# Three sublayers of a decoder written anew by groups of four batches: linear attention, quantised product, gelu product

## The chip, the cores and the metric

One core of a Trainium2 chip runs the whole decoder as one program. The metric is the device time of one execution in microseconds (us). Engines: TensorE (PE, its weight loads PEld), VectorE (DVE), ScalarE (ACT), GpSimd (POOL) and SyncE (SP), which issues the transfers.

## The reference

Twelve sublayers in a row, each `x = layernorm(x + f(x))`, over 16 batches of 128 rows and 128 features, in fp32. Three of them matter here.

```python
# sublayer 1: linear attention (x against ctx, 16 heads of 8)
q = elu1(x @ Wq + bq); k = elu1(ctx @ Wk + bk); v = ctx @ Wv + bv     # elu1(z) = z+1 if z>0 else exp(z)
q = q / norm of q; k = k / norm of k; masked rows of k are 0
out = (q @ (k.T @ v), head by head) @ Wo + bo
# sublayer 2: quantised product
y = x * rsqrt(mean(x*x) + 1e-6); s = 127 / max(|y|)
y = y + (clip(round(y * s), -128, 127) / s - y);  out = y @ (w_int8 * scale) + bias
# sublayer 11: gelu product
h = gelu(x @ w1 + b1)                                                # 128 -> 512
out = h @ w2 + b2
```

The norm of q is taken over the 128 rows of a batch for each feature, that of k over the 8 features of each head.

## The kernel before

X (128 rows in the partitions, 16 batches of 128 features) stays in SBUF, with XT its transpose and CT that of ctx. Each sublayer is a function; inside it stand one or more blocks, and all engines are through with a block before the next begins. Within a block each engine has its own list of instructions, in the order written, and waits by semaphores only. SyncE loads the next sublayer's weights in a sublayer's opening. The order of the work is written out by hand; there is no planner.

`Opening` (L191) starts each sublayer. VectorE makes mean and variance from the statistics that the sublayer before noted (`note_stats`, L184), ScalarE the root (L281); VectorE then normalises three of each four batches (L241) and GpSimd the fourth (L253). `turn` (L262) is TensorE's transposes into one PSUM bank per group of four batches (L270), `move` (L283) ScalarE's copy of a bank to XT (L288), `ready` the wait for a moved group, `rows` the wait for a normalised one, `loaded` that for the weights.

`linear_attention` (L940) has three blocks. The first projects batch by batch (L980, L981) in two alternating banks, and VectorE adds the biases (L989 to L991). The second works on whole tensors of 2048 columns on VectorE (L1003 to L1027), with one Exp and two Sqrt on ScalarE. The third is a loop of 8 turns over 2 batches: GpSimd copies K (L1047), TensorE multiplies K by V (L1055), VectorE masks and scales (L1078), TensorE multiplies with Q (L1058), ScalarE copies (L1069), TensorE multiplies with Wo (L1062), VectorE adds bias and X (L329, L331) and notes statistics (L188).

`quantised_ffn` (L1088): one block; VectorE does the whole quantising on 2048 columns (L1121 to L1154), then TensorE transposes (L1178) and multiplies (L1183), and VectorE adds (L1158, L1161).

`gelu_ffn` (L2458): all 16 transposes, then for each group of four batches four products of 512 columns (L2491), four Gelu (L2512), sixteen products of 128 columns (L2498), two additions (L2520, L2524) and statistics. TensorE waits for all four Gelu before the sixteen products:

```python
for c in range(C):
    pe.wait_ge(gelued.sem, gelued.at(0, C * t + c))
```

`head_attention` (L334) and `wide_attention` (L693) are not changed; a few of their instructions serve as measures: L592, an activation of 128 columns out of PSUM; L856, the same with a sum along the row, followed by the read of the sum; L654, a tensor_scalar of VectorE over 8 columns in SBUF; L528 and L551, tensor_tensor of GpSimd in SBUF. L169 is ScalarE's copy in the setup.

## Time and profile before

| what | value |
|---|---|
| runs | 2016.55, 2016.52, 2006.29 us; median 2016.52 |
| the profiled execution | 1999.46 us, span 1997.7 us |
| mean granted TensorE clock | 0.872 of full speed |
| busy: PE, PEld, DVE, ACT, POOL | 1489.2, 1077.9, 1240.3, 774.2, 421.0 us |
| instructions | 34568 |

A row of the timeline has its start and length in us from the span's start, the engine, the line of the program and the operation, what it writes and reads, and in brackets how long the engine had been idle and who released it. The clock is given as a share of full speed: 1.0 is 2.4 GHz, 0.5 is 1.2 GHz. An fp32 product shows as two matmul instructions, a transpose as one. An entry such as `all_X` is a tile.

### The profile page before, as it was taken

The numbers are of one execution on the slowest core, as the hardware profiler recorded it, in microseconds if no ns is written. First come the engines' busy times: TensorE is split into PE (matmuls) and PEld (weight loads), VectorE is DVE, ScalarE is ACT, GpSimd is POOL, SyncE is SP. The second block draws the span as 40 slices with busy tenths as digits, with TensorE's granted clock in tenths as the row PEclk, the third lists the DMA queues.
The fourth block names the chain that finished last, engine by engine and source line by source line (L and its number), as shares of the span: only waits on it lengthen the run. The fifth ranks groups of instructions, "written<-read, shape, count | busy, mean of one in ns | idle before, by whom it ended". The sixth has DMA issues, their size and how long they took to land. (4 is left out here: it accounts for less than half of the span.)

```text
span 1997.7 us, 34568 instructions
## 1 busy us (share of the span) xinstructions
PE 1489.2 (75%) x13107; PEld 1077.9 (54%) x13107; DVE 1240.3 (62%) x2882; ACT 774.2 (39%) x1704; POOL 421.0 (21%) x481
## 2 busy tenths in 40 slices
PE   4895416869989799998699988999999798300016
PEld 2563414436655677776688875566666466200014
DVE  2796574669958555555566655644433488787663
ACT  2782002437642455554355653522222287100003
POOL 1540002444200124444223220000000232100021
PEclk9898556979989899999799998999999999655558
DMA  2000000000010100000300000000000000121100
GB/s 80 2 3 3 0 8 21 1 33 2 2 63 1 43 1 2 1 2 1 127 2 2 1 2 19 1 1 1 1 1 1 23 3 3 49 37 32 34 8 21
DMA packets 29634, 31.83 MB, mean 16 GB/s; under 512 B 5456, under 2 KB 24865, under 8 KB 28833
## 3 DMA queue, kind: packets, MB, share of 16 engines
q1 hardware_dynamic: 29473, 29.66, 5.3%
q8 instruction: 104, 1.70, 0.4%
q14 instruction: 57, 0.47, 0.1%
HBM read 25.45 MB, written 4.19 MB: 15 GB/s over the span
## 5 line engine op out<-in xcount | busy, mean ns | idle before, releaser
L1788 DVE TENSOR_TENSOR sub_hid<-sub_act_g,psum 128x512 f32<-128x512 f32 x160 | 109.6, 686 | 172.3 <-ACT sub_act_g L1763 171.4
L1763 ACT ACTIVATE sub_act_g<-psum 128x512 f32<-128x512 f32 x160 | 95.1, 597 | 294.3 <-PE psum L1723 294.2
L1733 PEld LDWEIGHTS psum<-sub_experts_d,sub_hid 128*128 128x128 f32 x1280 | 165.5, 191 | 76.5 <-issue 61.7
L1733 PE MATMUL psum<-sub_experts_d,sub_hid 128*128 128x128 f32 x1280 | 170.6, 277 | 6.5 <-DVE sub_hid L1788 6.3
L1722 PE MATMUL psum<-all_XT,sub_experts_g 128*128 128x512 f32 x320 | 168.1, 607 | 2.0 <-DVE sub_hid L1788 2.0
L1723 PE MATMUL psum<-all_XT,sub_experts_u 128*128 128x512 f32 x320 | 165.8, 600 | 0.0
L253 POOL TENSOR_SCALAR all_X<-all_X,sub_norm_st 128x128 f32<-128x128 f32 x44 | 37.1, 853 | 599.9 <-DVE sub_norm_st L237 587.4
L2357 PE MATMUL psum<-all_ident,sub_count 16*128 16x16 f32 x1 | 0.3, 285 | 208.8 <-DVEq L2438 208.8
L281 ACT ACTIVATE sub_norm_st<-sub_norm_st,all_eps 128x16 f32<-128x16 f32 x11 | 3.4, 308 | 302.9 <-DVE sub_norm_st L235 302.9
L473 PE MATMUL psum<-all_ident,sub_P 128*128 128x128 f32 x768 | 108.3, 286 | 7.2 <-ACT sub_PT L584 3.6
L2357 PEld LDWEIGHTS psum<-all_ident,sub_count 16*128 16x128 f32 x1 | 0.2, 178 | 209.6 <-DVEq L2438 209.6
L592 ACT ACTIVATE sub_P<-psum,sub_less 128x128 f32<-128x128 f32 x384 | 104.7, 389 | 22.0 <-DVE sub_less L654 22.0
L1723 PEld LDWEIGHTS psum<-all_XT,sub_experts_u 128*128 128x128 f32 x320 | 61.8, 193 | 78.5 <-issue 78.5
L473 PEld LDWEIGHTS psum<-all_ident,sub_P 128*128 128x128 f32 x768 | 87.0, 145 | 28.0 <-issue 25.1
L528 POOL TENSOR_TENSOR sub_vx<-sub_V,sub_own 128x512 f32<-128x512 f32 x48 | 61.1, 1274 | 172.4 <-PE psum L486 172.4
L881 POOL TENSOR_TENSOR sub_P<-sub_P,sub_share 128x1024 f32<-128x1024 f32 x32 | 60.7, 1897 | 157.9 <-DVE sub_share L905 146.0
L856 ACT ACTIVATE sub_P<-psum,sub_less 128x128 f32<-128x128 f32 x256 | 91.1, 417 | 6.9 <-DVE sub_less L891 6.9
L440 PE MATMUL psum<-sub_kx,sub_QT 32*128 32x512 f32 x384 | 58.9, 682 | 29.5 <-DVE sub_P L662 13.3
L648 DVE TENSOR_REDUCE sub_mx<-psum 128x8 f32<-128x1024 f32 x48 | 58.6, 1221 | 25.9 <-PE psum L447 19.0
L847 ACT COPY sub_PT<-psum 128x1024 f32<-128x1024 f32 x32 | 33.1, 1034 | 93.1 <-PE psum L793 93.1
L580 ACT COPY sub_PT<-psum 128x1024 f32<-128x1024 f32 x48 | 48.6, 1012 | 45.8 <-PE psum L473 45.8
L856 ACT ACTIVATION_READ_ACCUMULATOR sub_P<-psum,sub_less 128x1 f32 x256 | 65.6, 256 | 0.0
(481 smaller groups left out, 3584.3 us busy)
## 6 DMA issues: line engine op xcount, KB each, us to landing
sub_experts_g<-in_f_g SPq DMA_DIRECT2D x1, 2048.0 KB
sub_experts_u<-in_f_u SPq DMA_DIRECT2D x1, 2048.0 KB
sub_experts_d<-in_f_d SPq DMA_DIRECT2D x1, 2048.0 KB
dist_scratch<-sub_dist SPq DMA_DIRECT2D x4, 256.0 KB, 2.9
sub_dist_rows<-dist_scratch SPq DMA_DIRECT2D x8, 128.0 KB, 3.4
costs_scratch<-sub_cost_rows SPq DMA_DIRECT2D x8, 128.0 KB, 3.0
sub_here<-costs_scratch SPq DMA_DIRECT2D x8, 128.0 KB, 3.9
sub_gates<-gate_scratch SPq DMA_DIRECT2D x8, 128.0 KB, 2.7
```

The costliest lines, as they stand in the source:

```text
L440: last = mm(m.PS[:, r, :], quarter(QT, r)[:, b, :], quarter(kx, r)[:, b % 2].rearrange("p i s -> p (i s)"), start=True, stop=not causal an ...
L473: last = nc.tensor.transpose(m.PS[:, 4 + j // 4, (j % 4) * S:(j % 4 + 1) * S], P[:, par, (NH // 2 if hi else 0) + j, :], m.ident[:])
L528: pool.tensor_tensor(vx[:, b % 2], V[:, b, :].unsqueeze(1).to_broadcast([128, 4, 128]), own[:], ALU.mult).then_inc(vx_ready.sem, 1)
L592: last = act.activation(P[:, b % 2, NH // 2 + j, :], m.PS[:, 2 + j // 4, (j % 4) * S:(j % 4 + 1) * S], ACT.Exp, bias=less[:, b % 2, j:j + ...
L648: dve.tensor_reduce(mx[:, par, NH // 2:NH], m.PS[:, 2:4, :].rearrange("p a (i s) -> p (a i) s", i=4), AX.X, ALU.max)
L856: last = act.activation(P[:, b % 2, 2 * h + i, j, :], m.PS[:, 2 * h + i, j * S:(j + 1) * S], ACT.Exp, bias=less[:, h, g:g + 1], scale=scal ...
L881: pool.tensor_tensor(probs, probs, share[:, h].unsqueeze(2).to_broadcast([S, 2 * H, S]), ALU.mult).then_inc(divided.sem, 1)
L1722: mm(m.PS[:, 2 * (u % 2), :], wg[:, u, :], x512, start=True, stop=True)
L1723: mm(m.PS[:, 2 * (u % 2) + 1, :], wu[:, u, :], x512, start=True, stop=True).then_inc(made.sem, 1)
L1733: last = mm(m.PS[:, 4 + e % 2, j * 128:(j + 1) * 128], hid[:, e % 2, c, j * 128:(j + 1) * 128], wd[:, chunks * e + c, :], start=(c == 0), ...
L1763: act.activation(act_g[:, n % 2, :], m.PS[:, 2 * (n % 2), :], ACT.Silu).then_inc(silued.sem, 1)
L1788: dve.tensor_tensor(hid[:, e % 2, u % chunks, :], act_g[:, n % 2, :], m.PS[:, 2 * (n % 2) + 1, :], ALU.mult).then_inc(freed.sem, 1)
```

## The change

All three functions work by groups of four batches (512 columns), and each is one block.

- Linear attention makes K transposed, as Q is: products of 512 columns into four banks each for K (from CT, ahead of the opening's transposes) and for Q. The exponential is taken straight from PSUM by ScalarE with the bias in it; VectorE takes min(exp, 1) and then max(z + bias + 1, that) out of PSUM (`take`). Squares and Q's sums go to ScalarE, K's sums by head to TensorE (a product with `headmask`, 16 columns a batch). K is transposed by TensorE and divided out of PSUM (`divide`); the mask of rows is multiplied into the shares. V x K is masked (`mask`), multiplied with Wo (`mix`), scaled by Q's share on ScalarE and then multiplied by Q (`output`), so Q x (KV) x Wo is done from the right. Each group's products stand beside the next group's steps. GpSimd adds the output bias to X ahead of the sums.
- The quantised product has squares, sums and the scaling on ScalarE batch by batch, the extremes taken from X itself on VectorE, the rounding with its scale in one instruction, and a group's products and sums beside the next group's quantising. The bias is a product of one row.
- The gelu product turns two groups, multiplies the first one, turns the other two, and then alternates one product of the next group with four of the group before; two buffers of hidden values, six banks; GpSimd adds the bias to X ahead.

The new lines, cut to their core and moved to the left (those removed are in the listing above):

```diff
 def linear_attention(m, A):
+    G = 4
+    GROUPS = NB // G
+    LATE = (0, 1, 3, 2)
...
+    opening.ready(pool, GROUPS - 1)
+    pool.tensor_tensor(m.X[:], m.X[:], bo[:].unsqueeze(1).to_broadcast([128, NB, D]), ALU.add).then_inc(biased.sem, 1)
...
+    def keys(g):
+        mm(m.PS[:, g, :], wkv[:, 0:128], flat(m.CT, g), start=True, stop=True).then_inc(k_made.sem, 1)
...
+    def sums(g):
+        if g == 0:
+            pe.wait_ge(q_taken.sem, q_taken.at(0, 2))
+        pe.wait_ge(k_squared.sem, k_squared.at(0, g))
+        for b in range(G * g, G * g + G):
+            last = mm(m.PS[:, 6, NH * b:NH * b + NH], square[:, b, :], m.headmask[:], start=True, stop=True)
+        if g == GROUPS - 1:
+            last.then_inc(summed.sem, 1)
...
+    def products(g):
+        pe.wait_ge(k_unit.sem, k_unit.at(0, LATE.index(g)))
+        pe.wait_ge(v_taken.sem, v_taken.at(0, g))
+        for j in range(G):
+            last = mm(m.PS[:, 4 + g, j * 128:(j + 1) * 128], V[:, G * g + j, :], unit[:, G * g + j, :],
+                      start=True, stop=True)
+        last.then_inc(kv_made.sem, 1)
+    def mix(g):
+        pe.wait_ge(kv_masked.sem, kv_masked.at(0, LATE.index(g)))
+        for j in range(G):
+            last = mm(m.PS[:, g, j * 128:(j + 1) * 128], mixed[:, G * g + j, :], wo[:], start=True, stop=True)
+        last.then_inc(mix_made.sem, 1)
+    def output(g):
+        pe.wait_ge(mix_scaled.sem, mix_scaled.at(0, LATE.index(g)))
+        for j in range(G):
+            last = mm(m.PS[:, 4 + g, j * 128:(j + 1) * 128], Q[:, G * g + j, :], gain[:, G * g + j, :],
+                      start=True, stop=True)
+        last.then_inc(y_ready.sem, 1)
+    opening.loaded(pe)
+    for g in range(GROUPS):
+        keys(g)
+    opening.turn(pe, range(GROUPS))
+    for g in range(GROUPS):
+        queries(g)
+    for g in range(GROUPS):
+        values(g)
+    for g in range(GROUPS):
+        sums(g)
+    for g in LATE:
+        turn_keys(g)
+    for i in range(GROUPS + 2):
+        if i < GROUPS:
+            products(LATE[i])
+        if 1 <= i < GROUPS + 1:
+            mix(LATE[i - 1])
+        if i >= 2:
+            output(LATE[i - 2])
...
+    opening.loaded(act)
+    for g in range(GROUPS):
+        act.wait_ge(k_made.sem, k_made.at(0, g))
+        act.activation(flat(ek, g), m.PS[:, g, :], ACT.Exp, bias=bcol[:, 1:2]).then_inc(k_exp.sem, 1)
+    opening.move(act, range(GROUPS))
+    for g in range(GROUPS):
+        act.wait_ge(q_made.sem, q_made.at(0, g))
+        act.activation(flat(eq, g), m.PS[:, 4 + g, :], ACT.Exp, bias=bcol[:, 0:1]).then_inc(q_exp.sem, 1)
+    act.preload_act_table(ACT.Sqrt)
+    for g in range(GROUPS):
+        act.wait_ge(k_taken.sem, k_taken.at(0, g))
+        act.activation(flat(square, g), flat(K, g), ACT.Square).then_inc(k_squared.sem, 1)
+    for g in range(GROUPS):
+        act.wait_ge(q_taken.sem, q_taken.at(0, g))
+        for b in range(G * g, G * g + G):
+            last = act.activation(eq[:, b, :], Q[:, b, :], ACT.Square, accum_out=ssq[:, b:b + 1])
+    act.drain()
+    act.activation(roots[:, NB * NH:], ssq[:], ACT.Sqrt)
+    act.wait_ge(summed.sem, summed.at(0))
+    act.activation(roots[:, 0:NB * NH], m.PS[:, 6, 0:NB * NH], ACT.Sqrt).then_inc(rooted.sem, 1)
+    act.wait_ge(q_share.sem, q_share.at(0))
+    for g in LATE:
+        act.wait_ge(mix_made.sem, mix_made.at(0, LATE.index(g)))
+        for j in range(G):
+            b = G * g + j
+            last = act.activation(gain[:, b, :], m.PS[:, g, j * 128:(j + 1) * 128], ACT.Copy,
+                                  scale=shares[:, NB * NH + b:NB * NH + b + 1])
+        last.then_inc(mix_scaled.sem, 1)
...
+    def take(dst, e, bank, bias, g, exped, taken):
+        dve.wait_ge(exped.sem, exped.at(0, g))
+        dve.tensor_scalar(flat(e, g), flat(e, g), 1.0, None, ALU.min)
+        dve.drain()
+        dve.scalar_tensor_tensor(flat(dst, g), m.PS[:, bank, :], bias, flat(e, g), ALU.add,
+                                 ALU.max).then_inc(taken.sem, 1)
...
+    for g in range(GROUPS):
+        take(K, ek, g, bcol1[:, 1:2], g, k_exp, k_taken)
+    for g in range(GROUPS):
+        take(Q, eq, 4 + g, bcol1[:, 0:1], g, q_exp, q_taken)
...
+    dve.wait_ge(rooted.sem, rooted.at(0))
+    dve.tensor_scalar(roots[:], roots[:], 1e-12, None, ALU.max)
     dve.drain()
+    dve.reciprocal(shares[:], roots[:]).then_inc(q_share.sem, 1)
...
+    for i in range(GROUPS + 1):
+        if i < GROUPS:
+            divide(LATE[i])
+        if i:
+            mask(LATE[i - 1])
+    dve.wait_ge(biased.sem, biased.at(0))
+    for g in LATE:
+        dve.wait_ge(y_ready.sem, y_ready.at(0, LATE.index(g)))
+        dve.tensor_tensor(four(m.X, g), four(m.X, g), block4(4 + g), ALU.add)
+        note_stats(dve, m, range(G * g, G * g + G))
...
 def quantised_ffn(m, A):
+    for g in range(GROUPS):
+        opening.rows(act, g)
+        for b in range(G * g, G * g + G):
+            act.activation(xq[:, b, :], m.X[:, b, :], ACT.Square, accum_out=total[:, b:b + 1])
+    act.drain()
+    act.activation(root, total, ACT.Sqrt, bias=m.eps6, scale=1.0 / D).then_inc(rooted.sem, 1)
+    act.wait_ge(shared.sem, shared.at(0))
+    for g in range(GROUPS):
+        for b in range(G * g, G * g + G):
+            last = act.activation(xn[:, b, :], m.X[:, b, :], ACT.Copy, scale=share[:, b:b + 1])
+        last.then_inc(scaled.sem, 1)
+    for g in range(GROUPS):
+        act.wait_ge(turned.sem, turned.at(0, g))
+        act.copy(four(xqT, g).rearrange("p a c -> p (a c)"), m.PS[:, g, :]).then_inc(moved.sem, 1)
...
+    def output(g):
+        pe.wait_ge(moved.sem, moved.at(0, g))
+        for j in range(G):
+            out = m.PS[:, 4 + g, j * 128:(j + 1) * 128]
+            mm(out, xqT[:, G * g + j, :], w[:], start=True, stop=False)
+            last = mm(out, m.ones[0:1, :], bias[:], start=False, stop=True)
+        last.then_inc(y_ready.sem, 1)
+    opening.loaded(pe)
+    for g in range(GROUPS):
+        pe.wait_ge(quant.sem, quant.at(0, g))
+        for j in range(G):
+            last = nc.tensor.transpose(m.PS[:, g, j * 128:(j + 1) * 128], xq[:, G * g + j, :], m.ident[:])
+        last.then_inc(turned.sem, 1)
+        output(g)
...
+    for g in range(GROUPS):
+        if g == 0:
+            opening.rows(dve, GROUPS - 1)
+        batches = slice(G * g, G * g + G)
+        dve.tensor_reduce(peak[:, 0, batches], four(m.X, g), AX.X, ALU.max)
+        dve.tensor_reduce(peak[:, 1, batches], four(m.X, g), AX.X, ALU.min)
...
+    def quantise(g):
+        batches = range(G * g, G * g + G)
+        dve.wait_ge(scaled.sem, scaled.at(0, g))
+        for b in batches:
+            dve.tensor_scalar(xq[:, b, :], xn[:, b, :], gain[:, b:b + 1], ROUND, ALU.mult, ALU.add)
+        dve.drain()
+        dve.tensor_scalar(four(xq, g), four(xq, g), ROUND, -128.0, ALU.subtract, ALU.max)
+        dve.drain()
+        dve.tensor_scalar(four(xq, g), four(xq, g), 127.0, None, ALU.min)
+        dve.drain()
+        for b in batches:
+            dve.scalar_tensor_tensor(xq[:, b, :], xq[:, b, :], step[:, b:b + 1], xn[:, b, :], ALU.mult, ALU.subtract)
+        dve.drain()
+        dve.tensor_tensor(four(xq, g), four(xq, g), four(xn, g), ALU.add).then_inc(quant.sem, 1)
...
+    def add(g):
         dve.wait_ge(y_ready.sem, y_ready.at(0, g))
+        dve.tensor_tensor(four(m.X, g), four(m.X, g), m.PS[:, 4 + g, :].rearrange("p (a c) -> p a c", a=G), ALU.add)
+        note_stats(dve, m, range(G * g, G * g + G))
+    for g in range(GROUPS):
+        quantise(g)
+        if g:
+            add(g - 1)
+    add(GROUPS - 1)
...
 def gelu_ffn(m, A):
...
+    def up(n):
+        t, c = divmod(n, C)
+        if n >= HELD:
+            pe.wait_ge(gelued.sem, gelued.at(0, n - HELD))
+        mm(m.PS[:, n % HELD, :], w1[:, c, :], m.XT[:, G * t:G * t + G, :].rearrange("p a c -> p (a c)"),
+           start=True, stop=True).then_inc(made.sem, 1)
+    def down(t, j):
+        if j == 0:
+            pe.wait_ge(gelued.sem, gelued.at(0, C * t + C - 1))
+            if t >= 2:
+                pe.wait_ge(added.sem, added.at(0, t - 2))
         for c in range(C):
+            last = mm(m.PS[:, 6 + t % 2, j * 128:(j + 1) * 128], hid[:, t % 2, c, j * 128:(j + 1) * 128], w2[:, c, :],
+                      start=(c == 0), stop=(c == C - 1))
+        if j == G - 1:
+            last.then_inc(y_ready.sem, 1)
+    opening.turn(pe, (0, 1))
+    opening.ready(pe, 0)
+    for c in range(C):
+        up(c)
+    opening.turn(pe, (2, 3))
+    opening.ready(pe, GROUPS - 1)
+    for n in range(C, C * GROUPS):
+        up(n)
+        down(n // C - 1, n % C)
+    for j in range(G):
+        down(GROUPS - 1, j)
...
+    opening.move(act, (0, 1))
+    for n in range(C * GROUPS):
+        t, c = divmod(n, C)
+        if n == C:
+            opening.move(act, (2, 3))
+        act.wait_ge(made.sem, made.at(0, n))
+        if t >= 2:
+            act.wait_ge(y_ready.sem, y_ready.at(0, t - 2))
+        act.activation(hid[:, t % 2, c, :], m.PS[:, n % HELD, :], ACT.Gelu,
+                       bias=b1[:, c:c + 1]).then_inc(gelued.sem, 1)
...
+        dve.tensor_tensor(x4, x4, m.PS[:, 6 + t % 2, :].rearrange("p (a c) -> p a c", a=G),
+                          ALU.add).then_inc(added.sem, 1)
         note_stats(dve, m, range(G * t, G * t + G))
...
```

How the change moves instructions, at three places. Names that begin with `sub_` are tiles of the sublayer, `all_` those of the whole program.

TensorE, linear attention, the products. Before, this is the body of the loop for two batches (`sub_kb` is the copy of K, `sub_kv` the masked product, `sub_oT` Q's product moved):

```order
L1055 MATMUL psum<-sub_V,sub_kb 128x128
L1058 REGISTER_ALU
L1058 MATMUL psum<-sub_Q,sub_kv 128x128
L1058 REGISTER_ALU
L1058 MATMUL psum<-sub_Q,sub_kv 128x128
L1061 REGISTER_ALU
L1062 MATMUL psum<-sub_w_o,sub_oT 128x128 x2
```

Now all 16 batches without a loop:

```order
L1022 MATMUL psum<-all_headmask,sub_square 128x16 x16
L1032 MATMUL psum<-all_ident,sub_K 128x128 x16
L1039 MATMUL psum<-sub_unit,sub_V 128x128 x8
L1046 MATMUL psum<-sub_w_o,sub_mixed 128x128 x4
L1039 MATMUL psum<-sub_unit,sub_V 128x128 x4
L1046 MATMUL psum<-sub_w_o,sub_mixed 128x128 x4
L1052 MATMUL psum<-sub_gain,sub_Q 128x128 x4
L1039 MATMUL psum<-sub_unit,sub_V 128x128 x4
L1046 MATMUL psum<-sub_w_o,sub_mixed 128x128 x4
L1052 MATMUL psum<-sub_gain,sub_Q 128x128 x4
L1046 MATMUL psum<-sub_w_o,sub_mixed 128x128 x4
L1052 MATMUL psum<-sub_gain,sub_Q 128x128 x8
```

Between a group's product and the next one that needs it stands a block of another group.

VectorE, quantised product, from the first scaling to the last group's products. Before:

```order
L1144 TENSOR_TENSOR sub_xq<-sub_xn,sub_st 128x2048
L1146 TENSOR_SCALAR sub_xq<-sub_xq 128x2048
L1148 TENSOR_SCALAR sub_xq<-sub_xq 128x2048
L1150 TENSOR_TENSOR sub_xq<-sub_xq,sub_st 128x2048
L1152 TENSOR_TENSOR sub_xq<-sub_xq,sub_xn 128x2048
L1154 TENSOR_TENSOR sub_xq<-sub_xq,sub_xn 128x2048
L1158 TENSOR_TENSOR sub_xn<-psum,sub_bias 128x512
```

Now, the second of four groups and the first one's addition:

```order
L1266 TENSOR_SCALAR sub_xq<-sub_xn,sub_st 128x128 x4
L1268 TENSOR_SCALAR sub_xq<-sub_xq 128x512
L1270 TENSOR_SCALAR sub_xq<-sub_xq 128x512
L1273 SCALAR_TENSOR_TENSOR sub_xq<-sub_xq,sub_st,sub_xn 128x128 x4
L1275 TENSOR_TENSOR sub_xq<-sub_xq,sub_xn 128x512
L1279 TENSOR_TENSOR all_X<-all_X,psum 128x512
L188 BN_STATS all_bn<-all_X 128x6 x4
```

An addition stands behind the quantising of the next group.

TensorE, gelu product. Before:

```order
L270 MATMUL psum<-all_ident,all_X 128x128 x16
L2491 MATMUL psum<-all_XT,sub_w 128x512 x4
L2498 MATMUL psum<-sub_w,sub_hid 128x128 x16
L2491 MATMUL psum<-all_XT,sub_w 128x512 x4
L2498 MATMUL psum<-sub_w,sub_hid 128x128 x16
```

Now:

```order
L270 MATMUL psum<-all_ident,all_X 128x128 x8
L2595 MATMUL psum<-all_XT,sub_w 128x512 x4
L270 MATMUL psum<-all_ident,all_X 128x128 x8
L2595 MATMUL psum<-all_XT,sub_w 128x512
L2604 MATMUL psum<-sub_w,sub_hid 128x128 x4
L2595 MATMUL psum<-all_XT,sub_w 128x512
L2604 MATMUL psum<-sub_w,sub_hid 128x128 x4
```

Half of the transposes stand behind the first four products, and each product of 512 columns is followed by four of the group before.

## Rows read from the trace of the kernel before

**Rows 1.** The page, section 2: granted TensorE clock in 40 slices of 50 us
```profile
PEclk9898556979989899999799998999999999655558
```

**Rows 2.** Timeline, VectorE, 155 to 300 us: start, length, instruction, [idle before <- releaser]
```profile
161.59 0.19 DVE L227 TENSOR_TENSOR sub_norm_st<-all_bn 128x16 f32<-128x16 f32 x1 [0.30 <-PEq L400]
...
163.37 3.43 DVE L241 TENSOR_SCALAR all_X<-all_X,sub_norm_st 128x128 f32<-128x128 f32 x12
...
185.19 1.22 DVE L1003 TENSOR_SCALAR sub_low<-sub_K 128x2048 f32<-128x2048 f32 x1
...
207.60 1.70 DVE L1024 RECIPROCAL sub_ssk<-sub_ssk 128x256 f32<-128x256 f32 x1
...
253.94 0.19 DVE L227 TENSOR_TENSOR sub_norm_st<-all_bn 128x16 f32<-128x16 f32 x1 [0.30 <-PEq L1041]
...
289.95 0.69 DVE L1158 TENSOR_TENSOR sub_xn<-psum,sub_bias 128x512 f32<-128x512 f32 x1 [4.83 <-PE psum L1183]
...
291.48 0.88 DVE L188 BATCH_NORM_STATS2 all_bn<-all_X 128x6 f32<-128x128 f32 x4
...
299.62 0.19 DVE L227 TENSOR_TENSOR sub_norm_st<-all_bn 128x16 f32<-128x16 f32 x1 [0.30 <-PEq L1108]
```

**Rows 3.** Timeline, all engines, 1935 to 1998 us
```profile
1946.43 0.18 DVE L227 TENSOR_TENSOR sub_norm_st<-all_bn 128x16 f32<-128x16 f32 x1 [0.30 <-PEq L2288]
...
1950.33 0.59 ACT L288 COPY all_XT<-psum 128x512 f32<-128x512 f32 x1 [1.22 <-PE psum L270]
...
1961.83 3.60 PE L2491 MATMUL psum<-all_XT,sub_w 128*128 128x512 f32 x8
...
1966.40 3.81 PE L2498 MATMUL psum<-sub_w,sub_hid 128*128 128x128 f32 x32 [0.98 <-ACT sub_hid L2512]
...
1989.49 0.19 DVE L227 TENSOR_TENSOR last_norm_st<-all_bn 128x16 f32<-128x16 f32 x1 [0.37 <-PEq L2474]
```

**Rows 4.** Windows: length, busy us (count) by engine, clock, DMA share, GB/s
```profile
184.00:212.00 28.00, 0.00 (x0) 0.00 (x0) 22.91 (x16) 5.42 (x4) 0.00 (x0) 0.55 0.00 0
212.00:254.00 42.00, 26.33 (x96) 21.48 (x96) 18.58 (x65) 5.53 (x17) 4.62 (x16) 0.54 0.00 0
254.00:285.00 31.00, 0.00 (x0) 0.00 (x0) 28.82 (x39) 0.61 (x2) 3.34 (x4) 0.50 0.06 12
1946.00:1990.00 44.00, 33.67 (x176) 23.92 (x176) 13.99 (x49) 16.22 (x23) 3.53 (x4) 0.89 0.00 1
351.00:680.00 329.00, 278.68 (x2529) 180.55 (x2528) 243.76 (x498) 150.47 (x296) 91.57 (x76) 0.94 0.07 22
```

**Rows 5.** Waits, 161 to 254 us: total us, times, longest
```profile
DVE sub_tmp L329 <- PE psum L1062: 14.4, 8, 1.9
```

**Rows 6.** Timeline, TensorE, 155 to 310 us
```profile
285.18 3.68 PE L1178 MATMUL psum<-all_ident,sub_xq 128*128 128x128 f32 x16 [33.50 <-DVE sub_xq L1154]
288.65 3.95 PE L1183 MATMUL psum<-sub_w,sub_xqT 128*128 128x128 f32 x32
```

**Rows 7.** Timeline, all engines, 54 to 62 us
```profile
54.24 1.26 POOL L528 TENSOR_TENSOR sub_vx<-sub_V,sub_own 128x512 f32<-128x512 f32 x1
54.43 1.09 DVE L654 TENSOR_SCALAR sub_less<-sub_mx 128x8 f32<-128x8 f32 x1
...
55.46 4.51 POOL L551 TENSOR_TENSOR all_X<-all_X,sub_b_o 128x2048 f32<-128x2048 f32 x1
55.56 2.18 ACT L592 ACTIVATE sub_P<-psum,sub_less 128x128 f32<-128x128 f32 x8 [4.62 <-DVE sub_less L654]
```

**Rows 8.** Timeline, ScalarE, 982 to 996 us
```profile
982.47 0.37 ACT L856 ACTIVATE sub_P<-psum,sub_less 128x128 f32<-128x128 f32 x1 [6.89 <-DVE sub_less L891]
...
987.63 0.45 ACT L856 ACTIVATE sub_P<-psum,sub_less 128x128 f32<-128x128 f32 x1
```

**Rows 9.** Timeline, all engines, 10 to 30 us
```profile
26.70 1.28 ACT L169 ACT_TABLE_LOAD   x1 [26.70 <-PEq L112]
...
27.99 1.31 ACT L169 COPY all_XT<-psum 128x512 f32<-128x512 f32 x2
```

More of the change, by code:

```diff
@@ L953, in linear_attention @@
+        bcol1, keep = sb("b_col1", [128, 2]), sb("keep", [128, NB])
         Q, K, V = (sb(n, [128, NB, 128]) for n in ("Q", "K", "V"))
-        projected, stored = m.named("projected", NB), m.named("stored", NB)
-        opening = Opening(m, ctx, (1, 2, 3, 5))
+        eq, ek = sb("exp_q", [128, NB, 128]), sb("exp_k", [128, NB, 128])
+        square = sb("square", [128, NB, 128])
+        unit, mixed, gain = (sb(n, [128, NB, 128]) for n in ("unit", "mixed", "gain"))
+        ssq, roots, shares = sb("ssq", [128, NB]), sb("roots", [128, NB * NH + NB]), sb("shares", [128, NB * NH + NB])
@@ new lines, in linear_attention, with four, flat, block4 @@
+        summed, rooted, q_share, biased = (m.named(n) for n in ("norm_sums", "norm_roots", "elu_low", "added"))
+        opening = Opening(m, ctx, (4, 5, 6, 7))
+        def four(t, g):
+            return t[:, G * g:G * g + G, :]
+        def flat(t, g):
+            return four(t, g).rearrange("p a c -> p (a c)")
+        def block4(bank):
+            return m.PS[:, bank, :].rearrange("p (a c) -> p a c", a=G)
+        def by_head(t, g):
+            return t[:, G * NH * g:G * NH * g + G * NH].unsqueeze(2).to_broadcast([128, G * NH, 8])
@@ new lines, in linear_attention, with quantised_ffn, sb, four @@
+        m.close(1)
+def quantised_ffn(m, A):
+    nc = m.nc
+    G = 4
+    GROUPS = NB // G
+    with ExitStack() as ctx:
+        def sb(name, shape, dt=F32):
+            return m.sb(ctx, name, shape, dt)
+        w32, w, scale, bias = sb("w32", [128, 128], I32), sb("w", [128, 128]), sb("scale", [128, 1]), sb("bias", [1, 128])
+        yield ([(w32[:], A["f0_w"]), (scale[:], A["f0_scale"].to_broadcast([128, 1])), (bias[:], A["f0_b"].unsqueeze(0))])
+        xn, xq, xqT = sb("xn", [128, NB, D]), sb("xq", [128, NB, D]), sb("xqT", [128, NB, S])
+        st, peak = sb("st", [128, 6, NB]), sb("peak", [128, 2, NB])
+        total, root, share, top, gain, step = (st[:, i, :] for i in range(6))
+        squares, rooted, shared = m.named("rms_sums"), m.named("rms_root"), m.named("scale_used")
+        scaled, quant = m.named("scaled", GROUPS), m.named("quantised", GROUPS)
+        turned, moved, y_ready = m.named("turned", GROUPS), m.named("turned_moved", GROUPS), m.named("y_ready", GROUPS)
+        opening = Opening(m, ctx)
+        def four(t, g):
+            return t[:, G * g:G * g + G, :]
@@ L1140, in _ @@
                 dve.drain()
-                dve.tensor_scalar(st[:, 4, :], st[:, 4, :], 127.0, None, ALU.mult)
+                dve.reciprocal(step, gain)
                 dve.drain()
-                dve.reciprocal(st[:, 5, :], st[:, 4, :])
-                dve.tensor_tensor(xq[:], xn[:], wide(st[:, 4, :]), ALU.mult)
-                dve.drain()
-                dve.tensor_scalar(xq[:], xq[:], ROUND, ROUND, ALU.add, ALU.subtract)
-                dve.drain()
-                dve.tensor_scalar(xq[:], xq[:], -128.0, 127.0, ALU.max, ALU.min)
@@ L1164, in _ @@
-            @block.scalar
-            def _(act):
-                opening.scalar(act)
-                act.wait_ge(squares.sem, squares.at(0))
-                act.activation(st[:, 1, :], st[:, 0, :], ACT.Sqrt, bias=m.eps6, scale=1.0 / D).then_inc(root.sem, 1)
-                for g in range(4):
-                    act.wait_ge(turned.sem, turned.at(0, g))
-                    act.copy(xqT[:, 4 * g:4 * g + 4, :].rearrange("p a c -> p (a c)"), m.PS[:, g, :]).then_inc(moved.sem, 1)
-            @block.tensor
@@ L2461, in gelu_ffn @@
     C, G = 4, 4
+    GROUPS = NB // G
+    HELD = 6
     with ExitStack() as ctx:
```

282 lines of the change are left out of this document (81 added, 201 removed).

## The prediction, made before the changed kernel was run

> **What bounds the kernel now.** The page first: TensorE's granted clock stands at its lower level (5 tenths, 1.2 of 2.4 GHz) in the slices from 200 to 300 us, in which most of the first two rewritten stages lie [rows 1]. Shares over 2 ms say little here, so I cut the span at the first instruction of each opening (L227): linear attention runs from 161.59 to 253.94 (92.35 us), the quantised product to 299.62 (45.68 us), the gelu product from 1946.43 to 1989.49, where the last norm opens (43.06 us) [rows 2, 3]. All three lie on the path that sets the end: stages are blocks, the next one starts when all engines are through, so what a stage loses in length the program loses.
>
> The busy time by stretch [rows 4] shows what limits each. Between 184 and 212 TensorE does nothing and VectorE is busy 22.9 of 28 us with 2048-column steps. Between 212 and 254 nobody is busy: TensorE 26.3, VectorE 18.6 of 42 us; eight turns of two batches, some 5.2 us each, in which the engines wait for one another (VectorE alone waits 14.4 us in eight waits for L1062 [rows 5]). Between 254 and 285 VectorE alone works, 28.8 of 31 us. In the gelu stage TensorE is the bound, 33.7 of 44 us.
>
> **Linear attention, new order, step by step (start 161.59).**
> - Opening to the last normalised batch: 163.37 + 3.43 = 166.8, as before [rows 2]. Three small steps, 0.4: 167.2. The keys' products now stand ahead of the transposes on TensorE. Four of 512 columns cost 3.60 at the upper clock [rows 3], twice that at the lower, so they run from 161.3 to 165 or 168, beside VectorE's norms. The exponentials of K follow the table load and hide too.
> - A take of 512 columns is a minimum in SBUF and a sum-and-maximum out of PSUM. The minimum: 1.22 for 2048 columns, 0.18 for 16 [rows 2], so about 0.18 + 0.26 = 0.44. The other: like the 0.69 of L1158 [rows 2]. With a drain and the usual overlap 1.1 together. Three takes of K end at 170.5.
> - Here GpSimd's new 2048-column addition (X += b_o) starts, once the fourth XT group is moved: the sixteen transposes behind the keys take 3.7 at most [rows 6], a copy 0.6, so between 169 and 171.5; I take 170.5. It lasts 4.51, and where GpSimd's L528 ran from 54.24 to 55.50, VectorE's L654, a tensor_scalar over 8 SBUF columns, took 1.09, to 55.52 [rows 7]: it stood until GpSimd was through. So a take's minimum waits; the PSUM forms don't. Bounds: 0 (no meeting) and 4.5; I take the meeting, as both engines are there at that time: K done at 175.0 + 1.1 = 176.1, Q's four takes at 180.5. Without the meeting the roots would come 1.8 earlier, since ScalarE's squares then set them.
> - ScalarE's squares with sums are 16 pairs. L856 is such a pair; from 982.47 to 987.63 are 15 pitches, 0.34 each [rows 8], 5.5 for 16. The first Q group is there at 177.2, so 182.8. Two roots: 183.6. The headmask sums of TensorE (16 small products, 0.46 each at worst, 7.4) run under it. V's four additions (0.69 each) hide on VectorE.
> - Maximum, reciprocal of 272 columns (1.70 for 256 [rows 2], 1.8), multiplication, drains: 2.9, then the first division, 0.7: 187.2.
> - Then 48 products in 12 blocks of four. Warm, L2498's sixteen take 3.81 [rows 3]: 0.95 a block. Cold, L1178's sixteen single-pass transposes take 3.68 [rows 6], 0.23 each, and a product has two passes: 1.84 a block. TensorE will have idled since about 182; in the quantised stage it began at 285.18 and was through 32 passes in 3.95 soon after [rows 6], so it rises within some 5 us. That makes 11.4 warm, 2.2 for the cold first blocks, 0.9 for waits that the interleaving does not cover: 201.7. Per block VectorE has 1.4 (division, mask) in three blocks, ScalarE four copies of 0.27 (eight in 2.18 [rows 7]), so both are covered by 2.9 of TensorE.
> - Last addition 0.69, four statistics 0.88, hand-overs 0.6: 203.9. **Gain 253.94 - 203.9 = 50.0**, between 41.8 (all blocks cold) and 54.0 (all warm, no meeting). The loop's GpSimd copies of K vanish, and so do the separate K mask (now in the 256 shares) and the second addition.
>
> **Quantised product (from 253.94).** Opening 5.2; weights 0.7; eight reductions of 512 columns, 0.65 each as a quarter of 2.3 and a fixed part, 5.2: 11.1 in. ScalarE's sixteen squares start at 2.7 and end at 8.2, hidden. Seven small steps 1.9: 13.0. Four quantise groups, each 4 x 0.29 (L241's pitch), twice 0.51, 4 x 0.27, 0.69 and drains, 4.2: 16.8 in all. Between them two additions with statistics, 1.6 each (L1158 and L188 [rows 2]): 33.1. The last group's way through TensorE is not hidden: 4 transposes 0.9, copy 0.6, 16 passes at 0.23, hand-overs 0.7: 5.9. The third addition lies beside it. 39.0, last addition and barrier: 40.8. **Gain 4.9**; with a warm clock 6.7. The bias product through one row is unseen here; it lies between nothing and a full product's 0.46, taken full. The narrower bias load and the two column loads are issued a stage ahead; no wait ends on them.
>
> **Gelu product (from 1946.43).** The first XT group was moved at 1950.92 [rows 3], so the first product starts near 1951.1 instead of behind all sixteen transposes. Four cold-to-warm products end at 1956.4; eight transposes and two moves that stand behind four gelus on ScalarE: 1958.7. Then 12 times (0.86 + 0.95) = 21.7, four times 0.95 and 0.4 of waits: 1984.6. One addition instead of two (0.69) and statistics 0.9: 1986.2 against 1989.1. **Gain 2.9**; bounds 2.0 and 3.5. GpSimd's 4.5 us addition ends near 1963, before the first result at 1966.
>
> **Sum:** 50.0 + 4.9 + 2.9 = 57.8. The profiled execution took 1999.46 (span 1997.7), so 1941.7 on its scale. The median shown is 2016.52, 17 us above it, and I count from the median: **1958.7**.
>
> **A rule against it.** A table load was done in 1.28, and a copy started at once behind it (26.70, then 27.99) [rows 9]; so the sum has 1.28 for the new Sqrt load between the exponentials and the squares.
> The Trainium skill (ScalarE: Activation LUTs, section What ACT_TABLE_LOAD costs) adds a flush of about 1.38 us to each switch of table set, 2.66 us in all, by which the estimate of the gain would be up to 1.4 us smaller. The trace does not agree with it there.
>
> **Rivals.**
> 1. *TensorE stays at the lower clock through the regrouped products.* For it: over 212 to 254 it was granted 0.54 although busy 26 us [rows 4]. Against: the new blocks follow one another closely, and in gelu 0.89 was granted. Twelve blocks cost 22 instead of 13.6, gelu gains 2.0: gain 48.5, 1968. The Trainium skill (TensorE: Matmul & The Clock Gate, section HAM oscillation) says that gaps between bursts bring back the slow clock each time; the rows of 212 to 254 agree.
> 2. *It is warm from the first block and the GpSimd meeting costs nothing:* 2.2 + 1.8 + 1.8 + 0.6 more: gain 64.2, 1952.
> 3. *The quantised product gains nothing,* since sixteen small SBUF steps on either engine take a third longer than the PSUM rows: 52.9, 1964.
> 4. *A table load holds ScalarE for twice its row:* gain 56.5, 1960.
> 5. *The change does not overlap what it says.* VectorE works in order, so a mask waiting for a block holds the next division; were nothing beside anything, a group costs about 7.8 (0.7, 1.2, 0.7, 1.2, 1.1, 1.2, 1.7), four 31 instead of 17: gain 44, 1973.
> 6. *Slower.* The clock's falls move. From 351 to 680 TensorE is busy 278.7 us at 0.94 [rows 4]; each us there done at the lower level costs a second one. If the earlier bursts left more than 68 us of this work at the lower level, the end would be over 0.5% later: with 75 us, 2034. Against: that stretch has no wait on the rewritten stages, and the clock follows what TensorE does.
> 7. *No change,* if the stages did not set the end: nothing speaks for it.
>
> **Chances.** Forecast 0.58, rivals 0.15, 0.07, 0.09, 0.03, 0.05, 0.02, 0.01. A measurement of this kernel tells about 0.5% (10 us) from no change. All but the last two are gains of over 10 us: faster 0.97, same 0.01, slower 0.02. The range: the runs of one kernel lie between 1999.5 and 2016.6, so its lower end is a full gain of 60.5 from the low one, 1939; its upper end takes in the cold clock and most of the serial case, 1971.
>
> **What would show it.** The stage from the L227 of linear attention to that of the quantised product should take 42 us (52 if cold or serial), the quantised 41, gelu 40. K's or Q's takes (L1113) should show one instruction of several us beside L998. The squares L1095 should end last before the roots. L1039, L1046 and L1052 should fill TensorE for some 14 us. I am wrong if TensorE idles over a third of that stretch, if another engine's wait ahead of the roots exceeds 5 us, or if stages that the diff does not touch change by over 10 us.

## The result and the profile after

The changed kernel took 1954.11 us (median of 4, 1952.76 to 1955.56) against 2012.93 for the kernel before on the same chip: ratio 0.971, interval 0.968 to 0.974. Run again later it took 1956.28 against 2008.36, ratio 0.974 (0.972 to 0.975). So 58.8 us of gain the first time and 52.1 the second; the kernel before scatters more (2006.29 to 2016.55). The profiled run took 1954.7, its span is 1952.9. The clock row of the page, against [rows 1]:

```profile
PEclk9998669789899899997999998999999899655558
```

Cut at each stage's first L227, as in [rows 2, 3], the spans give this table, in us ("before" and "before again" are two profiles of the same kernel):

| stage | before | before again | after | only linear | only quantised | only gelu |
|---|---|---|---|---|---|---|
| linear attention | 92.34 | 92.48 | 42.34 | 40.78 | 92.46 | 92.47 |
| quantised product | 45.68 | 46.34 | 48.89 | 46.27 | 48.91 | 46.33 |
| gelu product | 43.07 | 42.93 | 38.44 | 42.70 | 42.26 | 37.80 |
| biased cross attention | 159.43 | 165.41 | 165.54 | 164.38 | 163.97 | 166.25 |
| whole span | 1997.7 | 2003.0 | 1952.9 | 1957.1 | 2009.7 | 2000.4 |

Linear attention gave the 50.0 us that the prediction has (TensorE is busy 36.1 us in it instead of 43.9, VectorE 33.1 instead of 57.9); gelu gave 4.6 instead of 2.9; the quantised product lost 3.2 instead of gaining 4.9 (VectorE 31.4 instead of 37.8, but TensorE 27.7 instead of 7.4). Biased cross attention, which the diff does not touch, looks 6 us longer, but is as long in the second profile of the kernel before.

Windows of the changed kernel (length, then busy us and count of PE, PEld, DVE, ACT and POOL, clock, DMA share, GB/s), against [rows 4]: the opening and K, Q and squares, shares and products; then the other two stages:

```profile
162.25:175.00 12.75, 12.74 (x54) 7.75 (x55) 11.71 (x30) 10.47 (x16) 7.89 (x5) 0.87 0.03 7
175.00:187.00 12.00, 8.92 (x47) 8.54 (x46) 7.84 (x14) 7.26 (x38) 0.08 (x1) 0.69 0.00 0
187.00:204.50 17.50, 14.43 (x112) 13.73 (x110) 13.57 (x31) 4.71 (x17) 0.00 (x0) 0.92 0.01 1
204.60:253.50 48.90, 27.66 (x80) 18.84 (x80) 31.38 (x102) 12.51 (x54) 3.33 (x4) 0.52 0.04 8
1906.30:1944.70 38.40, 32.52 (x176) 23.45 (x176) 10.73 (x40) 16.00 (x23) 8.06 (x5) 0.91 0.00 1
```

Timeline of the changed kernel, linear attention, by engine:

```profile
162.25 0.18 DVE L227 TENSOR_TENSOR sub_norm_st<-all_bn 128x16 f32<-128x16 f32 x1 [0.30 <-PEq L400]
...
170.27 0.42 DVE L1113 TENSOR_SCALAR sub_exp_k<-sub_exp_k 128x512 f32<-128x512 f32 x1
170.76 0.75 DVE L1115 SCALAR_TENSOR_TENSOR sub_K<-psum,sub_b_col,sub_exp_k 128x512 f32<-128x512 f32 x1
171.43 3.94 DVE L1113 TENSOR_SCALAR sub_exp_k<-sub_exp_k 128x512 f32<-128x512 f32 x1
...
187.19 0.30 DVE L1132 TENSOR_SCALAR sub_roots<-sub_roots 128x272 f32<-128x272 f32 x1 [3.97 <-ACT sub_roots L1099]
...
190.01 1.29 DVE L1142 TENSOR_TENSOR sub_unit<-psum,sub_shares 128x512 f32<-128x512 f32 x2
...
170.44 4.65 POOL L998 TENSOR_TENSOR all_X<-all_X,sub_b_o 128x2048 f32<-128x2048 f32 x1 [3.07 <-ACT all_XT L288]
...
182.24 0.22 ACT L1097 ACTIVATE sub_roots<-sub_ssq 128x16 f32<-128x16 f32 x1
186.77 0.38 ACT L1099 ACTIVATE sub_roots<-psum 128x256 f32<-128x256 f32 x1 [4.32 <-PE psum L1022]
...
179.72 7.01 PE L1022 MATMUL psum<-all_headmask,sub_square 128*128 128x16 f32 x32 [2.32 <-DVE sub_Q L1115]
186.57 3.45 PE L1032 MATMUL psum<-all_ident,sub_K 128*128 128x128 f32 x16
190.75 2.05 PE L1039 MATMUL psum<-sub_unit,sub_V 128*128 128x128 f32 x16 [0.73 <-DVE sub_unit L1142]
```

The meeting of VectorE and GpSimd is there: one minimum (L1113) took 3.94 us beside the addition L998, its neighbours 0.42, and the sum-and-maximum forms out of PSUM (L1115) kept 0.75. ScalarE's own sums were ready at 182.24. What set the roots was TensorE: its head sums (L1022) waited for Q's third take, whose bank they use, then ran at the lower clock throughout.

The quantised stage:

```profile
220.31 0.69 DVE L1275 TENSOR_TENSOR sub_xq<-sub_xq,sub_xn 128x512 f32<-128x512 f32 x1
...
228.81 0.69 DVE L1279 TENSOR_TENSOR all_X<-all_X,psum 128x512 f32<-128x512 f32 x1 [4.03 <-PE psum L1223]
...
236.39 0.69 DVE L1279 TENSOR_TENSOR all_X<-all_X,psum 128x512 f32<-128x512 f32 x1 [1.83 <-PE psum L1223]
...
251.55 0.69 DVE L1279 TENSOR_TENSOR all_X<-all_X,psum 128x512 f32<-128x512 f32 x1 [5.95 <-PE psum L1223]
...
222.91 0.80 PE L1222 MATMUL psum<-sub_w,sub_xqT 128*128 128x128 f32 x2 [0.68 <-ACT sub_xqT L1212]
223.64 0.79 PE L1223 MATMUL psum<-sub_bias,all_ones 1*128 1x128 f32 x2
224.36 0.80 PE L1222 MATMUL psum<-sub_w,sub_xqT 128*128 128x128 f32 x2
...
223.64 0.50 PEld L1223 LDWEIGHTS psum<-sub_bias,all_ones 1*128 1x128 f32 x2 [0.23 <-issue]
224.36 0.50 PEld L1222 LDWEIGHTS psum<-sub_w,sub_xqT 128*128 128x128 f32 x2 [0.22 <-issue]
```

An fp32 product is two passes, and one starts every 0.72 us, 0.36 a pass, where I took 0.23 from the transposes of [rows 6]. At each change between the product of 128 rows and the one of 1 row the weight load stands still for 0.22 us, and the trace shows nothing that it waits for. A group of 16 passes takes 5.8 us, with transposes, copy and hand-overs 7.6 (L1279 at 228.81 and 236.39); VectorE has 3.8 for a group's steps and 1.6 for its addition. So TensorE sets the pace. VectorE waited for it 14.0 us in four waits, 5.9 at the longest:

```profile
DVE all_X L1279 <- PE psum L1223: 14.0, 4, 5.9
```

### The profile page after: what moved, and what is told of

It reads as the page before. It is cut to its first block and busy times, and to the rows that moved or that the text cites. A ratio compares the mean times of both kernels' runs of the same rounds, so it can differ in the third digit from the quotient of the medians.

```text
span 1952.9 us, 34426 instructions
## 1 busy us (share of the span) xinstructions
PE 1501.4 (77%) x13171; PEld 1084.3 (56%) x13171; DVE 1209.1 (62%) x2842; ACT 790.1 (40%) x1794; POOL 420.4 (22%) x467
## 5 line engine op out<-in xcount | busy, mean ns | idle before, releaser
L847 ACT COPY sub_PT<-psum 128x1024 f32<-128x1024 f32 x32 | 33.1, 1035 | 93.2 <-PE psum L793 93.2
```

## The experiments

Times are medians; each ratio is to the kernel before on the same chip. Stage lengths are cut at L227. The linear stage depends on when the clock falls and rises: six profiles hold this same new code for it (two of the change, only_linear and the three bias runs), and it takes 42.34, 40.83, 40.78, 42.33, 43.52 and 43.52 us. A difference of 2.7 us between two linear stages is thus within what one code shows.

**1. The kernel before again.** Is the longer cross attention an effect of the change, and does the clock make the scatter?

> The kernel before once more, unchanged. Its profiled execution took 1999.5 us while the timed ones lay between 2006.3 and 2016.6, and those of the changed kernel within 3 us. Theory (the spread of the kernel before comes from TensorE's clock in its stretches of sparse products, which the change removed): this profile is longer than 1997.7 by as much as its granted clock is lower, and the extra time lies in stages with TensorE work, most in linear attention and behind it. Rival (the spread has nothing to do with the clock, a chip or a launch effect): the mean clock is 0.872 as before and all stages are longer by the same share.

2007.09 against 2007.81, ratio 1.000 (0.998 to 1.001); cross attention 165.41, granted 0.91 where the first profile was granted 0.94 for its 159.43. The 6 us are the kernel before's own, and no effect of the change; they go with the clock, as the theory has it, but not in linear attention (92.34 and 92.48).

**2 to 4. One stage changed at a time** (the other functions as before).

> The kernel before with linear attention alone written anew. Theory: that stage goes from 92.3 to 42.3 us, the two others stay at 45.7 and 43.1; in time 50 us less than before, minus up to 6 that the stage behind the clustered attention loses to a clock that falls at another moment. Rival (the stages behind don't care): exactly 50.0 less in the profile and no stage behind it changed by over 1 us.

> The kernel before with the quantised product alone written anew. Theory: its stage becomes 48.9 us instead of 45.7, so the kernel is 3 us slower (0.2%, inside the noise of the times, to be read from the stage's length). Rival (its length came from the clock that the new linear attention left behind): 41 to 44 us here.

> The kernel before with the gelu product alone written anew. Theory: its stage takes 38.4 us instead of 43.1, whatever stands ahead of it, 4.6 less; all other stages as before within 1 us, apart from those with clock changes. Rival: the gain was 2.9 and the rest a luckier moment of the clock's rise; then 40 us.

Linear alone: 1964.32, ratio 0.979 (0.977 to 0.981); stage 40.78. Quantised alone: 2011.03, 1.001 (0.999 to 1.002); stage 48.91, cold (at the lower clock) throughout. Gelu alone: 2005.04, 0.999 (0.998 to 1.000); stage 37.80. By its stage the quantised part loses 2.6 to 3.2 us, gelu gains 4.5 to 5.3; neither is to be told from nothing in whole runs.

Linear alone is 43.5 us faster by the medians, 8 less than the 51.6 of its stage. In its profile two untouched stages behind cross attention (106.72 and 370.05 us) are 1.4 longer than in both profiles of the kernel before (105.3 and 368.7), so the rival, that the stages behind don't care, is out. The theory, that up to 6 us are lost there, has about the size; where all of it lies that profile, the fastest of the four runs, does not show.

**5. The change again.**

> The changed kernel once more, beside the same runs of the kernel before as the next three. The stages give 50.0 less, 3.2 more and 4.6 less, together some 51 to 52 us. Theory (the 58.8 us between the two medians was partly spread, since four runs of the kernel before lay high): 51 to 54 us under the kernel before, ratio 0.973 to 0.975. Rival (58.8 is real, 7 us are gained where no stage of the two profiles shows it): ratio 0.971 or less.

1956.28, ratio 0.974 (0.972 to 0.975), 52.1 us: the stages' sum, 50.0 - 3.2 + 4.6 = 51.4. The 58.8 of the first comparison held some scatter of the kernel before. The agreement of the 52.1 with the stages' sum is better than the method: the three single changes add up to 43 us by their medians (43.5 - 3.2 + 2.8), 9 less than together. No run shows where these 9 us lie.

**6 to 8. The bias product.** Four ahead of the four weight products; one of 512 columns ahead of the wait; through all 128 rows, still alternating.

```diff
# bias_ahead, for each group (the loop of `output` goes)
+for j in range(G):
+    mm(m.PS[:, 4 + g, j * 128:(j + 1) * 128], m.ones[0:1, :], bias[:], start=(j == 0), stop=False)
+for j in range(G):
+    last = mm(m.PS[:, 4 + g, j * 128:(j + 1) * 128], xqT[:, G * g + j, :], w[:], start=False, stop=(j == G - 1))
...
# bias_wide, ahead of pe.wait_ge(moved.sem, ...)
+mm(m.PS[:, 4 + g, :].rearrange("p (a c) -> p a c", a=G), m.ones[0:1, :],
+   bias[:].unsqueeze(1).to_broadcast([1, G, 128]), start=True, stop=False)
...
# full_bias: bias loaded to 128 partitions, times 1/128
-last = mm(out, m.ones[0:1, :], bias[:], start=False, stop=True)
+last = mm(out, m.ones[:], bias[:], start=False, stop=True)
```

> The changed kernel, with the four bias products of a group ahead of its four weight products instead of each behind its own (same count, same place). Theory (a pass costs 0.36 us at the lower clock instead of 0.23 because a product over 128 rows and one over 1 row take turns, so no weight load hides under the product before): passes of 0.23 to 0.25, eight products 3.7 instead of 5.8 us, a group's period 5.6 instead of 7.6, and the quantised stage 43 to 44 us instead of 48.9. Rival 1 (a one-row product is slow by itself): weight products at 0.46, bias products still 0.72, 4.8 a group, stage near 46. Rival 2 (accumulating into the same columns is what costs): as this one has accumulation too, but with four products between, it would also be fast, so this run doesn't tell it from the theory.

> The changed kernel, with one bias product of 512 columns for a group, issued ahead of the wait for the moved transposes. Theory: TensorE spends 1.7 us (lower clock) on it while ScalarE copies (the wait was 0.7), then 1.9 on four weight products; group period set by VectorE (5.4 us), so the quantised stage is 40 to 42 us instead of 48.9, 7 to 9 less in time. Rival (the weight products stay at 0.72 each as they accumulate): 2.9 for four, stage 43 to 44.

> The bias product goes through all 128 rows (ones times bias/128) instead of one; it still alternates with the weight product, two passes each. Theory A (in the change a pass costs 0.36 us because the weight load of a product with another number of rows does not go in beside the product ahead of it: 0.22 us of idle weight load at each of the eight changes of a group): with equal rows the pitch falls to 0.23 to 0.26 us a pass, a group of 16 passes takes about 4.1 instead of 5.8 us, the quantised stage 41 to 42 us as with the bias products ahead, the kernel 7 us shorter than the change (about 1946 to 1949). Rival B (it is the accumulation onto the same bank column by a second product, or the change of operands as such): the pitch stays 0.36, the stage 48.5 to 49.5, the kernel 1954 to 1957. Rival C (the small bias load to 128 partitions arrives late): over 50 us.

Ahead: 1945.26, ratio 0.968 (0.967 to 0.970), stage 41.38. Wide: 1948.35, 0.969 (0.967 to 0.971), stage 39.90. Full rows: 1950.23, 0.972 (0.970 to 0.974), stage 38.39. TensorE in the first group, ahead, then full rows:

```profile
222.81 2.07 PE L1221 MATMUL psum<-sub_bias,all_ones 1*128 1x128 f32 x8 [0.68 <-ACT sub_xqT L1212]
224.81 2.08 PE L1223 MATMUL psum<-sub_w,sub_xqT 128*128 128x128 f32 x8
```

```profile
225.57 0.64 PE L1223 MATMUL psum<-sub_bias,all_ones 128*128 128x128 f32 x2
225.99 0.64 PE L1222 MATMUL psum<-sub_w,sub_xqT 128*128 128x128 f32 x2
226.42 0.63 PE L1223 MATMUL psum<-sub_bias,all_ones 128*128 128x128 f32 x2
...
231.19 0.39 PE L1222 MATMUL psum<-sub_w,sub_xqT 128*128 128x128 f32 x2
231.42 0.39 PE L1223 MATMUL psum<-sub_bias,all_ones 128*128 128x128 f32 x2
```

```profile
224.98:228.55 3.57, 3.57 (x16) 3.57 (x17) 1.79 (x5) 0.00 (x0) 0.00 (x0) 0.50 0.00 0
230.20:232.10 1.90, 1.90 (x16) 1.86 (x16) 1.75 (x8) 0.00 (x0) 0.00 (x0) 1.00 0.00 0
```

At the same lower clock a pass starts every 0.25 us when the kinds stand apart, every 0.21 when they alternate with equal rows, and every 0.36 when they alternate with 128 rows and one. The 0.25 is a mean: taken one by one the passes of such a run start every 0.21 us, and each change of the number of rows adds 0.29 once (0.72 = 2 x 0.21 + 0.29; 2.00 = 8 x 0.21 + 0.29). So neither the second product nor its accumulation costs the time: the change of the number of rows does. In the second group of full rows the clock is at its upper level (last fence: 0.50, then 1.00) and a pass costs 0.11; in the change it stays at its lower level from 207 to 278 us. Full rows have the shortest stage, 10.5 us below the change, though not the shortest program; the expectation had 1946 to 1949, and at 0.972 (0.970 to 0.974) the whole run is not told apart from the change at 0.974 (0.972 to 0.975). Its profile, 1946.14 us, is the fastest of its four runs. In it setup and linear attention together were 1.9 us longer than in the change, another untouched stage 2.6 longer and cross attention 2.7 shorter; such shifts are as large as what the three variants' stages differ by. Of the expected stages, that of bias_wide (40 to 42) was met within 0.1, those of the other two came out 1.6 and 2.6 us below what was expected.

**9 and 10. What stands ahead of the roots.**

```diff
# late_pool, GpSimd
 opening.ready(pool, GROUPS - 1)
+pool.wait_ge(q_taken.sem, q_taken.at(0, GROUPS - 1))
 pool.tensor_tensor(m.X[:], m.X[:], bo[:]...)
...
# bank_four: order of late groups (1, 2, 3, 0)
-pe.wait_ge(q_taken.sem, q_taken.at(0, 2))
-    last = mm(m.PS[:, 6, NH * b:NH * b + NH], square[:, b, :], ...)
+pe.wait_ge(q_taken.sem, q_taken.at(0, 0))
+    last = mm(m.PS[:, 4, NH * b:NH * b + NH], square[:, b, :], ...)
...
```

> The changed kernel, with GpSimd's addition of the output bias in linear attention made to wait until VectorE has taken Q. Theory (VectorE's SBUF minimum stood 3.9 us because it shares a port with GpSimd): the fourth minimum takes 0.42, K is taken 3.5 us earlier, Q too, TensorE's head sums start 3.5 earlier (176.2 instead of 179.7) and, with no gap before them, more of them run at the upper clock: stage 42.3 to 36 to 39 us. V's additions, whose source is in PSUM, don't slow beside it (0.62 each). Rival (the long minimum had another cause, or GpSimd's addition only moves its conflict to V's additions or to the last sums): a stage of 42 us, with the 3.9 us now elsewhere.

> The headmask sums go to bank 4, which is free after the first take of Q, instead of bank 6, which is free after the third; the order of the late groups turns with it. GpSimd's addition still meets the fourth take of K. Theory (in the change the 64 passes of these sums start at 179.7 only because of the bank, take 7.0 us at the lower clock, and the roots wait for them 4.3 us on ScalarE): the sums start about 2.3 us earlier, at 177.4 or when the fourth group of K is squared, and the linear stage is 1.5 to 2.5 us shorter (39.8 to 40.8 from 42.3), the kernel 1952 to 1955. If the shorter gap also keeps the clock up, the sums take 3.7 to 5.4 instead of 7.0, ScalarE's Q squares end last (182.2) and the stage is 38 to 39.5. Rival (the sums are not what sets the end, the VectorE's shares or the product phase give it back): 42 to 42.6, kernel 1956.

Late GpSimd: 1951.26, ratio 0.971 (0.969 to 0.973), stage 38.93. Bank four: 1953.08, 0.973 (0.971 to 0.976), stage 39.84. With the late addition (first fence) no take is held (all eight minimums 0.42), and with either edit (second fence: bank four) the sums start right behind the products ahead of them, keep the upper clock for most of the time and take 4 us instead of 7 (5.4 in the change's second profile):

```profile
175.30 4.11 PE L1023 MATMUL psum<-all_headmask,sub_square 128*128 128x16 f32 x32
...
184.21 1.29 DVE L1143 TENSOR_TENSOR sub_unit<-psum,sub_shares 128x512 f32<-128x512 f32 x2
```

```profile
175.24 2.32 PE L1014 MATMUL psum<-sub_w_kv,all_CT 128*128 128x128 f32 x16 [1.71 <-DVE sub_K L1115]
177.56 4.01 PE L1022 MATMUL psum<-all_headmask,sub_square 128*128 128x16 f32 x32
```

From the stage's start to the first division it is 27.8 us in the change (162.25 to 190.01) and 22.9 with the late addition (161.34 to 184.21), 4.9 less; the stage is only 3.4 shorter, as the products behind take 16.1 instead of 14.6. In the six profiles with the change's linear code the first division starts 26.2 to 27.8 us into the stage, with bank four at 23.8: the earlier start lies outside the scatter for both edits. The whole stage does so for the late addition (38.93 against 40.8 to 43.5), and less clearly for bank four (39.84), whose run is not told apart from the change (0.973 against 0.974).

**11 and 12. Together.** Late addition and bank four, with the bias through full rows or with the bias products ahead.

> GpSimd's addition behind all takes, the headmask sums in bank 4, and the bias product through 128 rows, together. Alone they took 3.4, 2.5 and 10.5 us off their stages of the change. Theory (the first two meet in the same place: ScalarE's squares of Q set the roots once neither is in the way, so their gains do not add): linear stage 37.5 to 39 us, quantised 38.4 to 41 (by where the clock rises), gelu 38.4; the kernel 12 to 15 us shorter than the change, 1940 to 1944. Rival (they add): linear 36.4, kernel 1939 or less. Rival (the clock's rise moves and one of the untouched stages pays): over 1946.

> The same, with the four bias products of a group (one row) ahead of its four weight products instead of bias products through 128 rows. Theory (only two changes of the number of rows are left in a group, but a pass takes 0.25 us at the lower clock against 0.21 with equal rows): quantised stage 40 to 41.5, 1 to 3 us longer than with full rows, the kernel 1942 to 1946. Rival (grouping is as good as equal rows): within 1 us of it.

1944.82, ratio 0.969 (0.967 to 0.972), stages 39.68 and 40.12; and 1944.77, 0.969 (0.966 to 0.971), stages 39.65 and 41.68. The linear edits do not add: the stage is no shorter than with the late addition alone, above the 37.5 to 39 expected. The addition, moved behind the takes, now holds the small step ahead of the shares, 1.04 us instead of 0.30, until the addition ends at 183.52:

```profile
178.97 4.55 POOL L999 TENSOR_TENSOR all_X<-all_X,sub_b_o 128x2048 f32<-128x2048 f32 x1 [10.13 <-DVE sub_Q L1116]
...
182.64 1.04 DVE L1133 TENSOR_SCALAR sub_roots<-sub_roots 128x272 f32<-128x272 f32 x1 [1.46 <-ACT sub_roots L1100]
```

The first division still starts 22.5 us into the stage, 0.4 earlier than with the late addition alone, but from there to the stage's end it takes 17.2 us, with 0.81 granted from the first product on. The quantised stage is 1.6 us longer with the bias products ahead than with full rows, as expected, the whole run is not. Both are as fast as the bias products ahead alone (0.968): the best there is, some 10 us below the change, and no version beats it.

## Why the prediction held, and where it failed

The time lay 4.6 us below the 1958.7, inside the range. Part of that is luck. The forecast gain was 57.8 us and the three stages gave 51.4, so by the gain alone the time would have come out 6.4 us above the forecast. It came out below because the base was high: I counted from 2016.52, the median of three runs, and 25 later runs of the kernel before have 2007.81. The sum itself holds terms that missed both ways.

- **Linear attention, 50.0 forecast and measured.** The order is what I forecast, the 50.0 to the tenth is chance: the second profile of the same kernel has 40.83, a gain of 51.5. One step failed: "The headmask sums of TensorE [...] run under it". They waited 2.3 us for a PSUM bank and took 7.0 us, and the roots stood for them (4.3 us on ScalarE); the first division started at 27.8 us into the stage where I had 24.9. Experiments 9 and 10 each take that away. The products made up for it: I charged 2.2 us of cold blocks and a phase of 16.7 us from the first division's end, but TensorE, busy with sums and transposes until then, was at its upper clock from 190.75 on, and from the division's end (190.7) to the stage's end it took 13.9. So 2.9 us too little at the start and 2.8 too much at the end cancelled. Whether the long sums are what kept the products warm is not shown: with earlier sums (experiments 9 to 12) the phase from the first division took 16.1 to 17.2 us, but with the change's own linear code it took 14.6 in four profiles and 16.6 and 16.9 in two, full rows and wide. The meeting with GpSimd came where I had it (3.94 us on the fourth K take). "TensorE will have idled since about 182" was wrong: it was busy from 179.72 to 190. No run takes this stage's rewriting apart, so how much of the 50 us each of its parts gives is open.
- **Quantised product, 4.9 forecast, -3.2 measured.** The step that failed is "16 passes at 0.23", with its bias product "between nothing and a full product's 0.46": a weight product with its bias product took 1.45 us where my bounds end at 0.92, and a group's 16 passes 5.8 instead of 3.7. I had bounded the work of the row, and put the two changes of the number of rows, 0.29 us each, at nothing. I had VectorE as the bound at 5.8 a group; with 7.6 TensorE was. Rival 3 (it gains nothing) came nearest, by another cause: VectorE's small steps were cheaper than I took them (3.8 a group, not 4.2). With those changes gone or down to one between the two kinds of a group, the stage takes 38.4 to 41.7 in five profiles, about the 40.8 forecast.
- **Gelu, 2.9 forecast, 4.6 measured**, the order as forecast, its size above my bounds of 2.0 to 3.5. The first product starts 4.95 us into the stage (4.7 forecast); the fifth, which is where the term was too large, at 11.4 (12.3 forecast); a product of 512 columns with its four of 128 comes every 1.75 us instead of 1.81, 0.7 less over twelve. No run tells the early first product from the alternation:

```profile
1919.58 1.02 PE L2595 MATMUL psum<-all_XT,sub_w 128*128 128x512 f32 x2
1920.44 1.05 PE L2604 MATMUL psum<-sub_w,sub_hid 128*128 128x128 f32 x8
1921.33 1.02 PE L2595 MATMUL psum<-all_XT,sub_w 128*128 128x512 f32 x2
```

- **The rivals.** The cold products (1) did not come: 0.92 was granted from 187 to 204.5 us. Of rival 2 the warm first block came, the free meeting did not. Nor did the serial case (5) or the slower one (6): from 351 us on no untouched stage is longer than in the kernel before's second profile by over 1.1 us.
- **The table load (4).** Its row in the changed kernel starts at 173.55 and lasts 1.28 us, and the next function starts at 174.84, with no time between, as in [rows 9]. The extra flush that the Trainium skill states (ScalarE: Activation LUTs, section What ACT_TABLE_LOAD costs) does not show here either.
- **The signs of error I had named.** TensorE was busy 36.1 of the stage's 42.3 us, and no untouched stage changed by over 10 us. The squares L1095 should have ended last before the roots; L1022 did, 4.6 us behind them. But "another engine's wait ahead of the roots" came near its 5 us, and was the sign to watch.

The Trainium skill (SBUF — State Buffer, section Who interferes with whom) has the meeting as a lock that GpSimd and VectorE take for a whole instruction, the loser blocking fully. The rows agree: 3.94 and 1.04 us, each ending just behind the addition's end (175.37 against 175.09; 183.68 against 183.52).

## What to carry to other kernels

A small product added to a large one is priced by the changes in the number of rows that it makes on TensorE, not by its own rows: put unlike products into runs of their own, or give both the same number of rows. When a product is moved into another engine's shadow, ask which bank it writes and who still reads that bank. Work removed ahead of a phase of products did not come off the stage in full here, as the clock in that phase changed too: compare the whole stage, in several profiles, since one code scattered by 2.7 us. And count from a base of many runs: three of them put it 9 us too high.
